# Last attention of an eight-layer block on eight cores: score products of 32 rows at two row positions, another order on ScalarE

## The chip, the cores and the metric

One Trainium2 chip; the kernel runs on 8 of its cores at once, without any exchange between them. A core has five engines with instruction streams of their own: TensorE (PE; its weight loads are shown as PEld), VectorE (DVE), ScalarE (ACT), GpSimd (POOL) and SyncE (SP), which issues the DMAs. The metric is the device time in microseconds of the slowest core, as a median over runs.

## The reference

The input is `x` of 4 x 256 tokens x 256 features. Eight layers follow one another, each of the form `x = x + f(layernorm(x))`: a quantized product, a quantized FFN, an attention on memory tokens, a mixture of experts (MoE), a latent attention, a second MoE, an FFN chosen by token, and last a block with an attention and a MoE of its own. The change is in that last block's attention:

```
xn = _rmsnorm(x, w_ln1)
q = (xn @ Wq.T).reshape(b, s, NUM_HEADS, HEAD_DIM)      # 16 heads of 16
k = (xn @ Wk.T).reshape(b, s, NUM_HEADS, HEAD_DIM)
v = (xn @ Wv.T).reshape(b, s, NUM_HEADS, HEAD_DIM)
attn = jnp.einsum('bqhd,bkhd->bhqk', q, k) * scale
attn = jnp.where(causal[None, None], attn, -jnp.inf)
attn = jax.nn.softmax(attn, axis=-1)
h = jnp.einsum('bhqk,bkhd->bqhd', attn, v).reshape(b, s, hid)
x = residual + h @ Wo.T
```

Behind it come a second RMS norm and an MoE over 8 experts of 512 hidden units, top 2.

## The kernel before

Two cores share one of the 4 sequences: each computes all 256 tokens up to the last block, and there only its own 128 query tokens. All engines' programs are written out by hand, in the order in which they run, and meet through counting semaphores (`pe.wait_ge(sem(...), n)`); no scheduler moves anything.

Heads of 16 numbers are padded to 32 rows (`HP3`), so the 16 heads lie in four sets of 128 rows. `QUADS3` = 4 groups of 4 heads are worked on. PSUM has 8 banks of 128 x 512 numbers: banks 0 and 1 hold the scores of even groups, 2 and 3 those of odd groups, two heads in a bank; 4 and 5 take the turned probabilities, 6 the group's outputs, 7 the sum of the projections.

The steps of the stage, with the names that the text uses:

- Queries and keys i (TensorE, line 1257, `queries_keys`): products with one 128-row set of `Wq3` and `Wk3` into bank 6 or 7. VectorE's query move (line 1896, `move_queries`) writes the queries four times, each copy masked by `own_rows` so that only one head's 32 rows are not zero; ScalarE's key move (line 815, `move_keys`) copies the keys.
- Scores i (line 1269, `scores3`): four products 128 x 128 by 128 x 256, each over all 128 rows, of a masked copy with the same keys. Every float32 product shows as two matmul rows in the trace.
- Maxima i (DVE, line 1781, `row_max3`): mask and row maximum of four heads. Exps i (ACT, line 832, `exp3`). Probabilities i (DVE, line 1914, `probs3`): division by the row sums, into an SBUF tile.
- Turn i (line 1292, `turn_probs3`): eight 128 x 128 transposes into banks 4 and 5. Bank 4 is moved out by VectorE (line 1921), bank 5 by ScalarE (line 840), both `move_turned3`, 128 x 512 each.
- Outputs i (line 1307, `outputs3`): eight products with 32 output columns each, at four column positions, into bank 6. ScalarE moves them (line 821, `move_o3`). Projection i (line 1314, `project3`) adds them times `Wo3` to bank 7, which starts with the residual (lines 899 and 902).

TensorE's order is scores 0, scores 1, values, queries and keys 2 and 3; turn 0, scores 2, outputs 0; turn 1, scores 3, outputs 1, projection 0; turn 2, projection 1; turn 3; outputs 2, projection 2; outputs 3, projection 3. Then nine products with zeros (line 895, `idle_products`), the turned norm, the router (line 1071) and the last MoE (line 1344 and on). Between ScalarE's two first key moves stand casts of weights of the last MoE (line 800, 128 x 1024).

SyncE's program is one queue of DMAs: inputs, weights of the early layers, 14 chunks of MoE weights, then the six loads that `attn3_loaded` counts, then the rest of the chunks, each behind a wait for a free buffer.

## Time and profile before

| | us |
|---|---|
| median of 3 runs | 321.09 (319.29 to 344.86) |
| the profiled execution's own time | 322.36 |
| its span, slowest core (core 2) | 320.5 |
| spans of the 8 cores | 314.1 to 320.5 |
| shares of the chain that ended last (page) | PE 63%, DVE 17%, ACT 7% |
| the last attention on core 2, first queries to last projection | 243.4 to 273.8 |
| the last MoE on core 2, router to end | 277.0 to 320.5 |

Busy shares on core 2: PE 86%, PEld 69%, DVE 61%, ACT 55%, POOL 46%. TensorE's granted clock over the span is 0.963 of full speed on core 2 and 0.989 on cores 1 and 4.

The timeline gives an instruction's start and length; the engine named in brackets behind it is the one that ended its wait. The ends of matmuls are modelled and overlap the next one's start, so a row's length is up to a few tenths longer than what it adds to a row of products; the chain of waits gives the lengths without that overlap. The stretches' column PEclk is the granted clock: 1.00 is 2.4 GHz and 0.50 is 1.2 GHz.

### The profile page before, as it was taken

How to read it: one execution, taken by the hardware profiler on the slowest of the kernel's cores; microseconds unless marked ns; L12 is line 12 of the kernel's file. 1: busy time of each engine (PE TensorE's matmuls, PEld its weight loads, DVE VectorE, ACT ScalarE, POOL GpSimd, SP SyncE). 2: the span in 40 equal slices, each digit the busy share in tenths (PEclk: the TensorE clock that was granted, in tenths of full speed). 3: DMA queues.
4: the chain of work that ended last, by engine and by line, in shares of the span. 5: the costliest groups of instructions: out<-in, count | busy, mean ns of one | idle time of the engine just before them, and what ended most of it. 6: DMA issues, size and time to landing. Idle time of an engine off the chain costs nothing.

```text
span 320.5 us, 5148 instructions; the slowest of 8 cores (314.1 to 320.5 us)
## 1 busy us (share of the span) xinstructions
PE 275.5 (86%) x1768; PEld 222.2 (69%) x1776; DVE 194.0 (61%) x507; ACT 175.8 (55%) x427; POOL 146.5 (46%) x141
## 2 busy tenths in 40 slices
PE   1178898989987789999888999998988978899996
PEld 0134755879855677866677999986966856588885
DVE  4787577976648668582737765574656973542121
ACT  1597556745214647575684666632754752476651
POOL 2000004578306342605097898851928400089970
PEclk9989799999997789999999999999999995999999
DMA  6999920267920000000136564447047000787400
GB/s 165 236 298 329 297 113 1 59 189 197 287 75 2 0 0 2 3 0 2 49 107 190 149 174 157 132 131 265 2 143 250 3 0 0 187 302 250 150 0 16
DMA packets 13564, 39.36 MB, mean 123 GB/s; under 512 B 2603, under 2 KB 4139, under 8 KB 13323
## 3 DMA queue, kind: packets, MB, share of 16 engines
q1 hardware_dynamic: 13539, 39.04, 40.5%
q8 instruction: 14, 0.23, 0.3%
q14 instruction: 11, 0.09, 0.1%
HBM read 38.90 MB, written 0.13 MB: 122 GB/s over the span
## 4 chain that ended last, share of the span: by engine, by line
PE 63%; DVE 17%; ACT 7%; issue 5%; DMA 3%; POOL 3%; SPq 1%; DVEq 0%
PE ps L1093 13%; PE ps L1107 7%; PE ps L1344 7%; PE ps L1186 5%; PE ps L1360 4%; DMA big<-in_w3T 3%; PE ps L1269 2%; PE ps L1230 2%; DVE ps L1781 2%; PE ps L1292 2%; PE ps L1257 2%; PE ps L895 2%; POOL rounded L463 2%; PE ps L1219 2%; DVE big L1850 2%
## 5 line engine op out<-in xcount | busy, mean ns | idle before, releaser
L463 POOL TENSOR_TENSOR rounded<-raw,rounded 128x512 fp32r<-128x512 f32 (+1 forms) x43 | 51.1, 1191 | 37.6 <-ACT rounded L557 37.6
L1093 PE MATMUL ps<-x_hi,rounded 128*128 128x256 f32 x312 | 52.3, 290 | 2.1 <-POOL rounded L463 1.5
L457 POOL TENSOR_TENSOR rstd<-rtmp,neghalf 128x2 f32<-128x2 f32 (+1 forms) x10 | 6.8, 682 | 87.2 <-DVE rtmp L1399 63.4
L1093 PEld LDWEIGHTS ps<-x_hi,rounded 128*128 128x128 f32 x312 | 42.9, 191 | 3.3 <-POOL rounded L463 1.3
L1107 PE MATMUL ps<-rounded 128*128 128x256 f32 x258 | 37.2, 285 | 1.4 <-ACT rounded L692 0.7
L1107 PEld LDWEIGHTS ps<-rounded 128*128 128x128 f32 x258 | 33.5, 191 | 2.3 <-issue 1.9
L704 ACT ACTIVATE big<-ps 128x256 f32<-128x256 f32 x43 | 16.6, 387 | 31.3 <-PE ps L1093 31.2
L469 POOL TENSOR_TENSOR rounded<-raw,rounded 128x256 fp32r<-128x256 f32 x43 | 31.8, 740 | 3.1 <-ACT rounded L563 3.1
L1093 PE MATMUL ps<-x_lo,rounded 128*128 128x256 f32 x156 | 31.5, 283 | 0.0
L557 ACT CAST rounded<-raw 128x512 fp32r<-128x512 f32 (+1 forms) x43 | 25.3, 593 | 0.0
L1093 PEld LDWEIGHTS ps<-x_lo,rounded 128*128 128x128 f32 x156 | 24.3, 191 | 0.1
L539 POOL TENSOR_TENSOR rounded<-big,rounded 128x1024 fp32r<-128x1024 f32 x10 | 23.5, 2379 | 1.2 <-ACT rounded L800 1.2
L1963 DVE SCALAR_TENSOR_TENSOR small<-ps,cw,small 128x256 f32<-128x256 f32 x16 | 7.7, 484 | 26.2 <-ACT small L868 26.1
L895 PE MATMUL ps<-zero,ident 128*128 128x512 bf16 x84 | 22.4, 416 | 0.7 <-issue 0.3
L1344 PE MATMUL ps<-rounded,x_hi 128*128 128x512 f32 x64 | 22.2, 431 | 0.1
L1186 PE MATMUL ps<-KT_hi,rounded 128*128 128x256 f32 x64 | 16.7, 339 | 6.3 <-DVE big L1850 4.0
L764 ACT ACTIVATE ps<-ps,nmx 128x256 f32<-128x256 f32 x32 | 14.3, 446 | 12.6 <-DVE nmx L1781 12.5
L1750 DVE CAST rounded<-ps 128x512 fp32r<-128x512 f32 (+1 forms) x18 | 12.2, 677 | 13.8 <-PE ps L1107 13.5
L1744 DVE TENSOR_TENSOR ps<-ps,big 128x512 f32<-128x512 f32 (+1 forms) x18 | 12.2, 677 | 12.5 <-PE ps L932 8.7
L1781 DVE CUSTOM_DVE_ANT_0 ps<-ps,out 128x256 f32<-128x256 f32 x32 | 12.8, 454 | 10.8 <-PE ps L1186 10.7
L1186 PEld LDWEIGHTS ps<-KT_hi,rounded 128*128 128x128 f32 x64 | 12.6, 226 | 8.9 <-DVE big L1850 5.9
L563 ACT CAST rounded<-raw 128x256 fp32r<-128x256 f32 x43 | 18.0, 418 | 0.0
(309 smaller groups left out, 619.8 us busy)
## 6 DMA issues: line engine op xcount, KB each, us to landing
raw<-in_moe_w SPq DMA_DIRECT2D x35, 384.0 KB, 3.6
big<-in_moe_w SPq DMA_DIRECT2D x10, 768.0 KB, 7.5
raw<-in_moe_w SPq DMA_DIRECT2D x6, 768.0 KB, 7.9
big<-in_Wo SPq DMA_DIRECT2D x1, 2048.0 KB, 15.5
raw<-in_moe_w SPq DMA_DIRECT2D x8, 256.0 KB, 2.7
big<-in_WuqT SPq DMA_DIRECT2D x1, 768.0 KB, 12.9
big<-in_w1T SPq DMA_DIRECT2D x1, 704.0 KB, 8.2
big<-in_w3T SPq DMA_DIRECT2D x1, 704.0 KB, 10.8
```

Of the source, the lines that this page charges most:

```text
L463: G.tensor_tensor(gate_lo[n % GATE_SLOTS][:, 0:width], raw[:, n % RAW, 0:width], gate_hi[n % GATE_SLOTS][:, 0:width].bitcast(F32), ALU.sub ...
L469: G.tensor_tensor(down_lo[n % DOWN_SLOTS], raw[:, n % RAW, gate_width(n):chunk_width(n)], down_hi[n % DOWN_SLOTS].bitcast(F32), ALU.subtra ...
L539: G.tensor_tensor(gu4_lo[u % SPLIT4], unit_parts(u)[0], gu4_hi[u % SPLIT4].bitcast(F32), ALU.subtract).then_inc(sem("gu4_split"), 1)
L557: A.copy(gate_hi[n % GATE_SLOTS][:, 0:width], raw[:, n % RAW, 0:width]).then_inc(sem("gate_hi_made"), 1)
L563: A.copy(down_hi[n % DOWN_SLOTS], raw[:, n % RAW, gate_width(n):chunk_width(n)]).then_inc(sem("down_hi_made"), 1)
L704: ins = A.activation(kept_sg[:, c % KEPT, :], ps[:, bank, 0:T], ACT.Silu)
L895: pe.matmul(ps[:, bank, :], ident16[:, :], zero16[:, :], start=True, stop=True)
L1093: ins = pe.matmul(ps[:, c % GU_BANKS, j * T:(j + 1) * T], w[j][:, k, :], v[:, k, :], start=(i == 0), stop=(i == len(passes) - 1))
L1107: ins = pe.matmul(ps[:, 7, t * D:(t + 1) * D], h[i % 2][:, at:at + P], w, start=False, stop=False, skip_group_check=True)
L1186: ins = pe.matmul(o, q[:, (2 * g + h // 2) % 4, h % 2, tt * P:(tt + 1) * P], k[:, :], start=(j == 0), stop=(j == 2))
L1344: ins = pe.matmul(ps[:, u % SLOT_BANKS4, :], v[:, k, 0:P], w[u % SPLIT4][:, k, :], start=(i == 0), stop=(i == len(passes) - 1))
L1781: ins = V.tensor_tensor_reduce(out=score, in0=score, in1=left_out, scale=-scale, scalar=-3.0 * NEG, op0=ALU.add, op1=ALU.min, accum_out=nm ...
```

## The change

- Scores are products over 32 rows instead of 128: q3 holds one plain copy of the 128 queries' set, and a product reads the 32 rows of one head, of queries and keys alike. Head h of group i stands at row position `2 * (i % 2) + h // 2`, which is also the number of its PSUM bank; the products run in the order 0, 2, 1, 3, so two row positions take turns. A group now takes two heads from each of two sets, so scores 0 needs both sets of keys; so do scores 2.
- Head order changes with it: `v3` is read by `head3`, and `Wo3` comes by 8 DMAs of 32 rows instead of one, in the order of the new groups. `attn3_loaded` now counts 13 loads.
- The query move is a plain 128 x 128 copy instead of a 128 x 512 product with a mask. `own_rows` is still loaded.
- ScalarE moves outputs 0 right behind its part of turn 1, ahead of exps 2.
- ScalarE alone moves both banks of turn 2 (128 x 1024); VectorE does not take part.
- TensorE gets ten products with zeros of 256 columns ahead of turn 2.

The diff, cut to its core:

```diff
-        q3 = [small([P, 4, P]) for _ in range(2)]
+        q3 = [small([P, P]) for _ in range(2)]
...
+        def row_tile3(i, h):
+
+            return 2 * (i % 2) + h // 2
+
+        def head3(i, h):
+
+            return 4 * (2 * (i // 2) + h % 2) + row_tile3(i, h)
...
+            load(own_rows[:, :], "own_rows", "causal_loaded")
             load(causal01[:, :], "causal01", "causal_loaded")
-            load(own_rows[:, :], "own_rows", "causal_loaded")
...
-            for dst, n in ((Wq3, "Wq3"), (Wk3, "Wk3"), (Wv3, "Wv3"), (Wo3, "Wo3")):
+            for dst, n in ((Wq3, "Wq3"), (Wk3, "Wk3"), (Wv3, "Wv3")):
                 load(dst, n, "attn3_loaded")
+            for odd in range(2):
+                for h in range(4):
+                    r = row_tile3(odd, h) * HP3
+                    sp.dma_start(Wo3[h * HP3:(h + 1) * HP3, odd::2, :], a["Wo3"][r:r + HP3, h % 2::2, :]
+                                 ).then_inc(sem("attn3_loaded"), 16)
...
                 act.wait_ge(sem("attn3_q_moved"), i + 1)
                 if i >= 2:
-                    act.wait_ge(sem("attn_s_ready"), QUADS + i - 1)
+                    act.wait_ge(sem("attn_s_ready"), QUADS + 2)
...
-                A.copy(ET[p % 2][:, 4:8, :].rearrange("p j t -> p (j t)"), ps[:, 5, :]).then_inc(sem("attn_et_act"), 1)
+                first = 0 if p == QUADS3 - 2 else 1
+                A.copy(ET[p % 2][:, 4 * first:8, :].rearrange("p j t -> p (j t)"),
+                       ps[:, 4 + first:6, :].rearrange("p a n -> p (a n)")).then_inc(sem("attn_et_act"), 1)
...
             for p in range(QUADS3):
-                if p >= 2:
+                if p >= 3:
                     move_o3(p - 2)
                 if p + 1 == QUADS3 - 1:
                     exp3(p + 1)
                 move_turned3(p)
+                if p == 1:
+                    move_o3(0)
                 if 2 <= p + 1 < QUADS3 - 1:
                     exp3(p + 1)
...
-            pe.wait_ge(sem("attn3_loaded"), 16 * 6)
+            pe.wait_ge(sem("attn3_loaded"), 16 * 13)
...
                 if i >= 2:
                     pe.wait_ge(sem("attn3_p_ready"), i - 1)
-                pe.wait_ge(sem("attn3_k_moved"), i + 1)
-                for h in range(4):
-                    o = head_scores(i, h)
-                    ins = pe.matmul(o, q3[i % 2][:, h, :], k3[i % 2], start=True, stop=True)
+                pe.wait_ge(sem("attn3_k_moved"), 2 * (i // 2) + 2)
+                for h in (0, 2, 1, 3):
+                    rows = slice(row_tile3(i, h) * HP3, (row_tile3(i, h) + 1) * HP3)
+                    ins = pe.matmul(head_scores(i, h), q3[h % 2][rows, :], k3[h % 2][rows, :], start=True, stop=True)
                 ins.then_inc(sem("attn_s_ready"), 1)
 
-            pe.wait_ge(sem("causal_loaded"), 32)
...
+            def moved3(n):
+
+                return n if n <= QUADS3 - 2 else n - 1
+
+            def zeros_on_output(n):
+
+                for _ in range(n):
+                    pe.matmul(ps[:, 7, 0:D], ident16[:, :], zero16[:, 0:D], start=False, stop=False, skip_group_check=True)
+
             def turn_probs3(p):
+                if p == 2:
+                    zeros_on_output(10)
                 pe.wait_ge(sem("attn3_p_ready"), p + 1)
...
-                    pe.wait_ge(sem("attn3_et_dve"), p)
+                    pe.wait_ge(sem("attn3_et_dve"), moved3(p))
...
-                pe.wait_ge(sem("attn3_et_dve"), p + 1)
+                pe.wait_ge(sem("attn3_et_dve"), moved3(p + 1))
...
-                        ins = pe.matmul(ps[h * HP3:(h + 1) * HP3, 6, 0:P], v3[:, c, 4 * p + h, :], ET[p % 2][:, h * KD + c, :],
+                        ins = pe.matmul(ps[h * HP3:(h + 1) * HP3, 6, 0:P], v3[:, c, head3(p, h), :], ET[p % 2][:, h * KD + c, :],
...
                 if i >= 2:
-                    dve.wait_ge(sem("attn_s_ready"), QUADS + i - 1)
-                V.tensor_tensor(q3[i % 2], ps[:, 6 + i % 2, 0:P].unsqueeze(1).to_broadcast([P, 4, P]),
-                                own_rows[:, :].unsqueeze(2).to_broadcast([P, 4, P]), ALU.mult).then_inc(sem("attn3_q_moved"), 1)
+                    dve.wait_ge(sem("attn_s_ready"), QUADS + 2)
+                V.tensor_copy(q3[i % 2], ps[:, 6 + i % 2, 0:P]).then_inc(sem("attn3_q_moved"), 1)
...
                 if p < QUADS3 - 2:
                     move_turned3(p)
-            move_turned3(QUADS3 - 2)
             move_turned3(QUADS3 - 1)
```

ScalarE's order from the moves of turns 0 and 1 to the last output moves. Names: `big` holds the turned probabilities, `ps,es3` are the exps, `small<-ps 128x128` is an output move. Before:

```order
L840 COPY big<-ps 128x512 [waits attn_e_turned] x2
L832 ACTIVATE ps,es3<-ps,nmx 128x256 [waits attn_max_ready]
L832 ACTIVATE ps,es3<-ps,nmx 128x256 x3
L821 COPY small<-ps 128x128 [waits attn_o_done]
L832 ACTIVATE ps,es3<-ps,nmx 128x256 [waits attn_max_ready]
L832 ACTIVATE ps,es3<-ps,nmx 128x256 x3
L840 COPY big<-ps 128x512 [waits attn_o_done,attn_e_turned]
L821 COPY small<-ps 128x128 [waits attn_o_done]
L840 COPY big<-ps 128x512 [waits attn_o_done,attn_e_turned]
L821 COPY small<-ps 128x128 [waits attn3_y_ready,attn_o_done] x2
```

and in the changed kernel:

```order
L854 COPY big<-ps 128x512 [waits attn_e_turned] x2
L834 COPY small<-ps 128x128 [waits attn_o_done]
L845 ACTIVATE ps,es3<-ps,nmx 128x256 [waits attn_max_ready]
L845 ACTIVATE ps,es3<-ps,nmx 128x256 x3
L845 ACTIVATE ps,es3<-ps,nmx 128x256 [waits attn_max_ready]
L845 ACTIVATE ps,es3<-ps,nmx 128x256 x3
L854 COPY big<-ps 128x1024 [waits attn_o_done,attn_e_turned]
L834 COPY small<-ps 128x128 [waits attn_o_done]
L854 COPY big<-ps 128x512 [waits attn_o_done,attn_e_turned]
L834 COPY small<-ps 128x128 [waits attn3_y_ready,attn_o_done] x2
```

The output move that stood between the two groups of exps now stands ahead of both, and the copy behind the exps of group 3 is 128 x 1024 instead of 128 x 512.

TensorE's order from outputs 1 to projection 1 (`ps<-big 32x128` are outputs, `ps<-big,small` a projection, `ps<-ident,big` a turn). Before:

```order
L1307 MATMUL ps<-big 32x128 [waits attn3_oT_ready,attn3_et_dve,attn_et_act]
L1307 MATMUL ps<-big 32x128 x7
L1314 MATMUL ps<-big,small 128x256 [waits attn3_oT_ready]
L1292 MATMUL ps<-ident,big 128x128 [waits attn3_et_dve,attn_et_act,attn3_p_ready]
L1292 MATMUL ps<-ident,big 128x128 x7
L1314 MATMUL ps<-big,small 128x256 [waits attn3_oT_ready]
L1292 MATMUL ps<-ident,big 128x128 [waits attn3_et_dve,attn_et_act,attn3_p_ready]
```

and in the changed kernel:

```order
L1335 MATMUL ps<-big 32x128 [waits attn3_oT_ready,attn3_et_dve,attn_et_act]
L1335 MATMUL ps<-big 32x128 x7
L1342 MATMUL ps<-big,small 128x256 [waits attn3_oT_ready]
L1305 MATMUL ps<-zero16,ident16 128x256 x10
L1320 MATMUL ps<-ident,big 128x128 [waits attn3_et_dve,attn_et_act,attn3_p_ready]
L1320 MATMUL ps<-ident,big 128x128 x7
L1342 MATMUL ps<-big,small 128x256 [waits attn3_oT_ready]
L1320 MATMUL ps<-ident,big 128x128 [waits attn3_et_dve,attn_et_act,attn3_p_ready]
```

Ten products of `zero16` with `ident16`, without a wait of their own, now stand between projection 0 and turn 2.

## Rows read from the trace of the kernel before

**Rows 1.** Timeline, TensorE, core 2: start, length (us), line, tile, count, [idle before, releaser]

```profile
246.34 3.69 PE L1269 MATMUL ps<-small 128*128 128x256 f32 x16
...
254.21 1.04 PE L1292 MATMUL ps<-ident,big 128*128 128x128 f32 x8
...
258.38 1.09 PE L1292 MATMUL ps<-ident,big 128*128 128x128 f32 x8
...
262.23 0.67 PE L1307 MATMUL ps<-big 128*32 128x128 f32 x16 [1.03 <-ACT small L821]
...
264.22 1.97 PE L1292 MATMUL ps<-ident,big 128*128 128x128 f32 x8 [0.69 <-DVE big L1914]
267.03 1.22 PE L1314 MATMUL ps<-big,small 128*128 128x256 f32 x2 [0.84 <-ACT small L821]
268.05 1.91 PE L1292 MATMUL ps<-ident,big 128*128 128x128 f32 x8
...
273.11 0.70 PE L1314 MATMUL ps<-big,small 128*128 128x256 f32 x2 [0.41 <-ACT small L821]
...
276.98 0.58 PE L1071 MATMUL ps<-router,xnT 128*128 128x8 f32 x4 [0.39 <-ACT xnT L574]
```

**Rows 2.** Chain of waits, 246 to 274 us: start us, us, what

```profile
259.47 1.74 PE ps L1269 x8
```

**Rows 3.** Timeline, VectorE, core 2

```profile
245.09 0.69 DVE L1896 TENSOR_TENSOR small<-ps,own_rows 128x512 f32<-128x512 f32 x1 [0.28 <-PE ps L1257]
...
248.34 0.43 DVE L1781 CUSTOM_DVE_ANT_0 ps<-ps,causal 128x256 f32<-128x256 f32 x1 [1.31 <-PE ps L1269]
...
261.23 0.43 DVE L1781 CUSTOM_DVE_ANT_0 ps<-ps,causal 128x256 f32<-128x256 f32 x1 [0.97 <-PE ps L1269]
...
276.58 0.29 DVE L1428 COPY xnT<-ps 128x128 f32<-128x128 f32 x1 [0.49 <-PE ps L887]
```

**Rows 4.** Timeline, TensorE, core 1

```profile
260.26 1.09 PE L1292 MATMUL ps<-ident,big 128*128 128x128 f32 x8 [0.69 <-DVE big L1914]
262.20 0.70 PE L1314 MATMUL ps<-big,small 128*128 128x256 f32 x2 [0.84 <-ACT small L821]
263.10 1.07 PE L1292 MATMUL ps<-ident,big 128*128 128x128 f32 x8 [0.20 <-DVE big L1921]
...
266.88 0.70 PE L1314 MATMUL ps<-big,small 128*128 128x256 f32 x2 [0.42 <-ACT small L821]
267.42 2.10 PE L895 MATMUL ps<-zero,ident 128*128 128x512 bf16 x9
```

**Rows 5.** Stretches of core 2: length, busy us by engine, clock, DMA share, GB/s

```profile
264.30:271.00 6.70, 5.85 (x34) 4.37 (x34) 2.70 (x4) 1.88 (x6) 0.00 (x0) 0.50 0.00 0
```

**Rows 6.** Stretches of core 5, same columns

```profile
258.00:271.50 13.50, 11.83 (x61) 6.77 (x60) 4.16 (x9) 2.46 (x8) 0.55 (x1) 0.50 0.26 69
```

**Rows 7.** Timeline, ScalarE, core 2

```profile
247.06 0.37 ACT L815 COPY small<-ps 128x256 f32<-128x256 f32 x1
...
259.99 0.46 ACT L832 ACTIVATE ps<-ps,nmx 128x256 f32<-128x256 f32 x1
...
261.80 0.28 ACT L821 COPY small<-ps 128x128 f32<-128x128 f32 x1
```

**Rows 8.** Groups by line and shape, 243 to 274 us: busy us, mean ns

```profile
L840 ACT COPY big<-ps 128x512 f32<-128x512 f32 x4 | 2.4, 588 | 7.9 <-PE ps L1292 7.9
...
L800 ACT CAST rounded<-big 128x1024 fp32r<-128x1024 f32 x1 | 1.0, 1048 | 0.0
```

**Rows 9.** Timeline, the DMA queue of SyncE

```profile
75.28 0.43 SPq L390 DMA_DIRECT2D big<-in_Wo  x1
```

**Rows 10.** Waits, DMA queue of SyncE: us in total, times, longest us

```profile
SPq L421 <- POOL rounded L469: 160.2, 33, 69.4
```

**Rows 11.** Timeline, TensorE, core 5

```profile
260.12 1.22 PE L1314 MATMUL ps<-big,small 128*128 128x256 f32 x2 [0.84 <-ACT small L821]
...
272.58 0.58 PE L1071 MATMUL ps<-router,xnT 128*128 128x8 f32 x4 [0.39 <-ACT xnT L574]
```

More of the change, by code:

```diff
@@ L1885, in _ @@
             ch.sync()
-            dve.wait_ge(sem("attn3_loaded"), 16 * 6)
+            dve.wait_ge(sem("attn3_loaded"), 16 * 13)
             normed("attn3", lambda t: V.scalar_tensor_tensor(xn[:, t, :], ps[:, t, 0:D], rstd2[:, t:t + 1], wln1,
```

## The prediction, made before the changed kernel ran

> **What bounds the kernel now.** I read the page first: the slowest core's span is 320.5 us, and TensorE carries 63% of the chain that ended last, VectorE 17%, ScalarE 7% (the table of the section on the profile). These are averages over eight layers. The change touches one stage of 30 us, so I went on to the timelines of the three engines in that stage, on the slowest core (core 2), and to its chain of waits.
>
> The stage has three parts. From 246.34 to 261.2 TensorE is the chain without a gap: scores 0 and 1 take 3.69, and scores 3 take 1.74 of the chain [rows 1, 2]. Then four maxima, the probabilities' division and turn 2 follow one another: the first maximum starts at 261.23 and turn 2 at 264.22 [rows 1, 3]. The third part, from turn 2 to the end of projection 3 (273.11 + 0.71 = 273.8), is short steps that wait for each other.
>
> In the third part something else matters more than any wait. Turn 2 took 1.97 on core 2 and 1.09 on core 1, projection 1 took 1.22 and 0.70, turn 3 took 1.91 and 1.07 [rows 1, 4]. Core 2's granted clock there is 0.50, the 1.2 GHz level, and it is so from about turn 2's start to 271 [rows 5]. Before the fall TensorE had stood idle 1.03 ahead of outputs 1 and 0.69 ahead of turn 2 [rows 1]. Core 1, with the same two idles, kept 2.4 GHz and went from turn 2 to the end of projection 3 in 7.32 (260.26 to 267.58), core 2 in 9.6: 2.3 us for the low clock. On core 5 the clock stayed low for 13.5 us [rows 6]. So each core's end depends on where its clock falls and how long it stays down.
>
> **The change part by part.** The sum goes along core 2.
>
> *Scores.* A group's four products take 1.74 now [rows 2]. With two row positions at a time, the lower bound is half, 0.87; the upper bound is 1.74, no overlap at all. What could stand between is the weight load: still 128 columns for every product. The nearest row is a turn, eight rows that also load 128 columns each and took 1.04 [rows 1], and a group of scores is eight rows too. I take 1.02. That column positions do overlap is seen in the outputs: 16 rows in 0.67 [rows 1], where eight transposes need 1.04.
>
> *Later start.* Scores 0 now wait for both key moves. The second ended at 247.06 + 0.37 = 247.43 [rows 7]. The query move ahead of it falls from 0.69 to the 0.29 of a 128 x 128 copy [rows 3], so 247.03, against a start at 246.34: 0.7 later. Then 0.72 less for the products: the first maximum comes at about 248.3, as now (248.34) [rows 3]. Behind them TensorE has two groups' products saved, 1.44, less the 0.71 of the later start: turn 0 could start 0.7 before its 254.21 [rows 1], at 253.5. I take 253.7, since VectorE's probabilities, up to now hidden behind those products, are only some 0.2 earlier.
>
> *Turn 0 to turn 2.* Turn 1 stood 4.17 behind turn 0, with scores 2 in between, so now 4.17 - 0.72 = 3.45: 257.15. The first maximum of group 3 stood 2.85 behind turn 1, with scores 3 in between, so now 2.13: 259.3. From there to turn 2 it is 2.99 as before [rows 1, 3]: 262.25, 2.0 earlier. Exps 2 must be done by then. ScalarE's output move ahead of them costs 0.28; it starts behind its part of turn 1 (about 258.8), four exps take 1.8 (259.99 to 261.80) [rows 7], and they end near 260.9, just when the fourth maximum of group 3 does. So this move is free by a hair; without that cover it costs 0.3.
>
> *Outputs 0 early.* Outputs 1 no longer wait 1.03 for the output move behind exps 2 [rows 1]; they start near 259.2. That gain isn't on the path, as turn 2 waits for probabilities; it moves idle time to the place ahead of turn 2. Into that go the ten zero products: nine of 512 columns took 2.10 [rows 4], so ten of 256 take 1.2 at 2.4 GHz, 2.4 at 1.2 GHz. Projection 0 ends near 260.4, the zeros at 261.6, ahead of 262.25: hidden. At the lower clock they would end at 262.8 and cost 0.5.
>
> *Turn 2 moved by ScalarE alone.* 128 x 1024 takes 1.05, 128 x 512 takes 0.59 [rows 8]: projection 1, behind the next output move, starts 0.46 later. On core 1 it stood 1.94 behind turn 2 [rows 4], so 2.40. Turn 3 follows about 0.55 behind, at 2.95 instead of 2.84. It costs 0.1 on the path, but opens TensorE's idle ahead of projection 1 from 0.84 to 1.3. From turn 3 to the end of projection 3 core 1 took 4.48 [rows 4].
>
> *Loads.* Seven more DMAs in SyncE's queue at 75 us, 0.43 each by the present one's row [rows 9], are 3 us for the chunk loads behind them. These wait longest 69.4 us for buffers [rows 10], and each is wanted far later, so 0; the cover gone, 3 us. The earlier end of outputs 3 starts the next unit loads earlier, with nothing to collide with.
>
> *The sum.* At 2.4 GHz throughout: 262.25 + 2.95 + 4.48 = 269.7 instead of 273.8, that is 4.1. But the clock. The idle times ahead of turn 2 (about 0.7 with the zeros) and ahead of projection 1 (1.3) now lie on both sides of turn 2 and come to more than the 1.03 and 0.69 that the fall followed. I expect it to fall again, later: behind turn 2, with projection 1 and turn 3 at 1.2 GHz. That costs 0.4 and 0.85 by the rows of core 2 against core 1, about 1.25. The end is then near 270.9, 2.9 earlier. Behind the stage nothing changes: the last MoE stays 43.5 us (277.0 to 320.5). The profiled execution's own 322.36 goes to 319.5. It stands 1.3 above the median of 321.09, which goes to **318.2**.
>
> **Rivals.**
>
> - A, the forecast: clock falls again, later and short. 318.2. Chance 0.40.
> - B, the clock stays up on the late cores: the 4.1 of above, 317.0. For it: core 1 kept it, and the zeros fill 1.2 of idle. Against it: cores 2 and 5 fell, and the second idle is longer than either was. Chance 0.22.
> - C, weight loads show. The load part of a row in a turn is 0.13; if 0.1 of it stands bare in each of four pairs, on top of 0.87, a group takes 1.3. Between A and E turn 2 moves by 2.65 for 0.72 more a group (below), so for 0.28 more it comes 1.0 later: 319.2. Chance 0.12.
> - D, the clock stays down, as on core 5. From projection 1 to the router it took 12.46 there [rows 11]. From 262.25 + 2.40 that gives a router at 277.1, where core 2 has 276.98 [rows 1]: no gain, 321.2. One late core of four is enough, as the slowest decides. Chance 0.14.
> - E, slower: the row positions do not overlap. A group stays at 1.74, all is 0.7 late from the first scores on, and turn 2 comes at 264.9. With the clock as before (9.6) and 0.46 more ahead of projection 1 the end is 275.0, 1.2 later: 322.3. For it: no row of this kernel shows row positions. It decides from about 1.45 us a group on. Chance 0.08.
>
> The Trainium skill, TensorEngine Tiling, Key Properties, says that a change of tiling mode drains TensorE. Scores would change it twice a group. The outputs, which change it as well, show no gap; this would only add a tenth or so to each group.
>
> **How the numbers follow.** The prediction is A's, 318.2. Rivals B (317.0) and C (319.2) lie near it; D (321.2) must be in the range, and E (322.3) is left out, with the 0.04 that no case holds. Where the clock falls moves a run by a us or more (before: 319.29, 321.09, and 322.36 profiled), so the range goes from 1.0 below B to 0.6 above D: 316.0 to 321.8. Two per cent, about what a measurement of this kernel can tell from no change, is 6.4 us. Even B with scores at the lower bound gives under 5, so faster by over 2% has 0.03; slower by over 2% would need E and a clock that stays down on top, 0.02; within 2% has 0.95.
>
> **What would show it.** Scores: 4 products (8 rows) in about 1.0 us instead of 1.74, scores 0 starting 0.7 later in the stage, and turn 2 on core 2 15.2 behind the start of scores 0 instead of 17.9 (246.34 to 264.22). Outputs 1 without the wait for line 821's move, zeros ended before the probabilities. The turn-2 copy at 1.05 and projection 1 at 2.4 behind turn 2. The clock: one low stretch behind turn 2 on most cores. The forecast fails if a group takes over 1.45, if the zeros hold turn 2 up, or if the low stretch reaches the idle products on a late core.

## The result, and the profile after

The changed kernel took 316.97 us (median of 12 runs, 315.47 to 319.20), the kernel before, in runs on the same chips, 320.03 (12 runs). The ratio is 0.9908, with a 95% interval of 0.9882 to 0.9934: 2.9 us faster, less than 2%, but clearly not nothing. In some executions, whatever the kernel, the cores of one die show a lower granted clock over much of the span and take some per cent longer; the ratios are of executions without that (one kernel below has too few for a ratio), the medians of all. The profiled execution took 316.89, its slowest core (core 0) 315.1. Beside the profiled 322.36 of before that is 5.5 less. Not all of that is the change: core 2 started the stage's first queries at 243.41 before, core 0 starts them at 240.91 now, after the same work in both kernels. 2.5 of the 5.5 lie there, and 2.8 in the stage.

The start of the stage before (timeline, TensorE, core 2 of the kernel before):

```profile
243.41 2.88 PE L1257 MATMUL ps<-xnT,big 128*128 128x128 f32 x16 [0.52 <-ACT xnT L574]
```

So I read all places from the first queries on, and call "the stage" what lies between them and the router of the last MoE: 33.57 on core 2 before, with the router's row in [rows 1]. The same timeline of the changed kernel, core 0, answers to [rows 1]:

```profile
240.91 2.88 PE L1274 MATMUL ps<-xnT,big 128*128 128x128 f32 x16 [0.52 <-ACT xnT L587]
244.67 1.16 PE L1287 MATMUL ps<-small 32*128 32x256 f32 x16 [0.88 <-ACT small L828]
245.76 1.99 PE L1294 MATMUL ps<-big,xnT 128*128 128x256 f32 x8
...
250.96 1.09 PE L1320 MATMUL ps<-ident,big 128*128 128x128 f32 x8 [0.59 <-DVE big L1941]
251.99 1.13 PE L1287 MATMUL ps<-small 32*128 32x256 f32 x8
252.95 0.27 PE L916 MATMUL ps<-zero,ones 1*128 1x256 bf16 x1
...
254.38 1.09 PE L1320 MATMUL ps<-ident,big 128*128 128x128 f32 x8
...
256.46 0.66 PE L1335 MATMUL ps<-big 128*32 128x128 f32 x16
...
257.59 1.25 PE L1305 MATMUL ps<-zero,ident 128*128 128x256 bf16 x10
259.69 1.10 PE L1320 MATMUL ps<-ident,big 128*128 128x128 f32 x8 [0.84 <-DVE big L1941]
262.05 1.22 PE L1342 MATMUL ps<-big,small 128*128 128x256 f32 x2 [1.27 <-ACT small L834]
263.06 1.91 PE L1320 MATMUL ps<-ident,big 128*128 128x128 f32 x8
...
271.70 0.58 PE L1088 MATMUL ps<-router,xnT 128*128 128x8 f32 x4 [0.39 <-ACT xnT L587]
```

Four things are to be seen. Scores 0 and 1, sixteen rows, take 1.16 where they took 3.69. Ahead of turn 0 TensorE now waits 0.59 for the probabilities; before it waited for nothing there. Outputs 1 have no wait, the zeros end at 258.84, and 0.84 of idle time is left ahead of turn 2. And projection 1 and turn 3 ran at half speed here. The windows of this core say how long, and how the last MoE stands:

```profile
core 0: us, PE busy (x) PEld busy (x) DVE busy (x) ACT busy (x) POOL busy (x), PEclk, DMA share, GB/s
240.91:271.70 30.79, 25.54 (x200) 18.21 (x201) 18.36 (x57) 16.27 (x50) 7.77 (x5) 0.94 0.12 41
261.79:265.19 3.40, 3.14 (x18) 2.52 (x22) 0.17 (x1) 0.38 (x3) 0.00 (x0) 0.51 0.02 5
271.70:315.10 43.40, 40.72 (x197) 33.37 (x197) 12.08 (x33) 23.52 (x47) 28.49 (x12) 1.00 0.44 153
```

The low stretch is 3.4 us, from 2.1 behind turn 2, where [rows 5, 6] had 6.7 and 13.5. Core 3 ran the same rows at 2.4 GHz (timeline, TensorE, core 3):

```profile
260.62 1.09 PE L1320 MATMUL ps<-ident,big 128*128 128x128 f32 x8 [0.84 <-DVE big L1941]
262.99 0.70 PE L1342 MATMUL ps<-big,small 128*128 128x256 f32 x2 [1.27 <-ACT small L834]
263.52 1.04 PE L1320 MATMUL ps<-ident,big 128*128 128x128 f32 x8
```

Everything else in the stage is alike on the eight cores to 0.05 us, so the stages of each of these two kernels have two or three lengths, by where the clock falls (one profiled execution of each kernel, all in us):

| | scores 0 to turn 2 | stage, clock never low | stage on the eight cores | mean |
|---|---|---|---|---|
| before | 17.88 | 31.28 (1 core) | 33.4 to 33.6 (5 cores), 35.8 (2 cores) | 33.80 |
| changed | 15.02 | 29.30 (4 cores) | 30.75 to 30.79 (4 cores) | 30.04 |

At full clock the path is 1.98 shorter; the rest of the 3.76 between the means is less time at the low clock. VectorE, core 0, answers to [rows 3]: the second query move, the first maximum, then the last of group 3's maxima and the reciprocal with which the division of group 2's probabilities begins.

```profile
243.83 0.29 DVE L1924 COPY small<-ps 128x128 f32<-128x128 f32 x1 [0.95 <-PE ps L1274]
245.84 0.43 DVE L1809 CUSTOM_DVE_ANT_0 ps<-ps,causal 128x256 f32<-128x256 f32 x1 [1.72 <-PE ps L1287]
...
258.08 0.14 DVE L1809 DVE_READ_ACCUMULATOR2_ANT nmx<- 128x1 f32 x1
258.20 0.18 DVE L1939 RECIPROCAL rs<-es 128x4 f32<-128x4 f32 x1
```

The same reciprocal in the kernel before, VectorE, core 2:

```profile
262.73 0.17 DVE L1912 RECIPROCAL rs<-es 128x4 f32<-128x4 f32 x1
```

ScalarE, core 0 of the changed kernel, answers to [rows 7, 8]: the second key move, the end of exps 2, and turn 2's copy:

```profile
244.15 0.37 ACT L828 COPY small<-ps 128x256 f32<-128x256 f32 x1
...
257.86 0.23 ACT L845 ACTIVATION_READ_ACCUMULATOR ps<-ps,nmx 128x1 f32 x1
...
260.82 1.01 ACT L854 COPY big<-ps 128x1024 f32<-128x1024 f32 x1 [0.64 <-PE ps L1320]
```

### The profile page after: what moved, and what is told of

Its sections match the earlier page's. It is cut to its first block, busy times and chain, and to the rows that moved or that the text cites. A ratio compares the mean times of both kernels' runs of the same rounds, so it can differ in the third digit from the quotient of the medians.

```text
span 315.1 us, 5173 instructions; the slowest of 8 cores (310.9 to 315.1 us)
## 1 busy us (share of the span) xinstructions
PE 270.9 (86%) x1778; PEld 218.0 (69%) x1786; DVE 191.3 (61%) x506; ACT 175.9 (56%) x427; POOL 146.4 (46%) x141
## 4 chain that ended last, share of the span: by engine, by line
PE 61%; DVE 17%; ACT 9%; issue 5%; POOL 3%; DMA 3%; SPq 1%; DVEq 0%
PE ps L1110 14%; PE ps L1124 8%; PE ps L1372 7%; PE ps L1203 5%; PE ps L1388 4%; DMA big<-in_w3T 3%; DVE ps L1809 3%; PE ps L1247 2%; PE ps L919 2%; POOL rounded L476 2%; PE ps L1236 2%; ACT big L624 2%; DVE big L1878 2%; PE ps L1320 2%; PE ps L949 2%
## 5 line engine op out<-in xcount | busy, mean ns | idle before, releaser
L1110 PEld LDWEIGHTS ps<-x_hi,rounded 128*128 128x128 f32 x312 | 43.5, 193 | 3.4 <-POOL rounded L476 1.3
L1110 PE MATMUL ps<-x_lo,rounded 128*128 128x256 f32 x156 | 31.7, 285 | 0.0
L1778 DVE CAST rounded<-ps 128x512 fp32r<-128x512 f32 (+1 forms) x18 | 12.2, 676 | 13.8 <-PE ps L1124 13.5
```

The costliest lines, as they stand in the source:

```text
L1110: ins = pe.matmul(ps[:, c % GU_BANKS, j * T:(j + 1) * T], w[j][:, k, :], v[:, k, :], start=(i == 0), stop=(i == len(passes) - 1))
```

## The experiments

Stage lengths are those of the eight cores of one profiled execution of each kernel. Each run's ratio is to the kernel before on its own chip; the intervals are 0.2 to 0.4% wide to each side, so between two variants the stage tells more than the time.

**The parts apart.** The row positions alone: ScalarE's order, turn 2's shared move and TensorE's row without zeros as before. Against the changed kernel:

```diff
-                first = 0 if p == QUADS3 - 2 else 1
+                first = 1
...
-                if p >= 3:
+                if p >= 2:
                     move_o3(p - 2)
...
-                if p == 1:
-                    move_o3(0)
...
-                if p == 2:
-                    zeros_on_output(10)
```

> The kernel before with only the row positions (short scores, head order, plain query copy, Wo3 in 8 loads); ScalarE's order, the shared move of turn 2 and TensorE's lack of zeros are as before. Theory 1 (the row positions bring the gain, the rest guards it): turn 2 comes about 15.2 us behind the start of scores 0, as in the changed kernel, but outputs 1 again wait for the output move behind exps 2, so TensorE idles about 2 us ahead of outputs 1 and the clock falls earlier and on more cores. Time 318.0 to 319.0, 1 to 2 us below before, 1 to 2 above the changed kernel. Theory 2 (the row positions are all of it): 317.0, as the changed kernel. Theory 3 (the gain is ScalarE's order and the zeros): 320.0, as before.

Measured: 317.71 us, ratio 0.9930 (0.9904 to 0.9956). All eight cores have a stage of 29.96 to 30.12, mean 30.05, and on all of them the clock falls 1.3 to 2.0 ahead of turn 2, for 3.4 us. Turn 2 stands 15.3 to 15.6 behind scores 0 (17.88 before), so the row positions alone bring it forward, as theory 1 has it; the time is 0.3 below that theory's range. Timeline, TensorE, core 2 of that kernel:

```profile
258.49 0.96 PE L1331 MATMUL ps<-big 128*32 128x128 f32 x16 [1.69 <-ACT small L834]
...
260.40 1.90 PE L1316 MATMUL ps<-ident,big 128*128 128x128 f32 x8
```

Then the other half alone: scores over 128 rows as before, with ScalarE's new order, its sole move of turn 2, and the zeros (against the kernel before):

```diff
-                if p >= 2:
+                if p >= 3:
                     move_o3(p - 2)
...
                 move_turned3(p)
+                if p == 1:
+                    move_o3(0)
...
+                if p == 2:
+                    zeros_on_output(10)
```

> The kernel before with its scores over 128 rows, plus ScalarE's new order, turn 2 moved by ScalarE alone and the ten zero products. Theory 1: turn 2 stays 17.9 us behind the start of scores 0, outputs 1 lose their wait, the idle time ahead of turn 2 shrinks from 0.69 + 1.03 to about 0.5, projection 1 stands 2.4 behind turn 2. The clock falls behind turn 2 or not at all. Time 318.5 to 319.5. Theory 2: 320.0, no change. Theory 3: 317.0.

Measured: 318.14 us, ratio 0.9950 (0.9929 to 0.9971). The stage is 31.30 to 31.32 on every core and the clock is low on none. That is the length that one core of before had, where the clock did not fall (31.28). So this half shortens nothing at full clock; what it saved is the low stretches. Timeline, TensorE, core 2 of that kernel, with the idle times around turn 2:

```profile
258.74 1.09 PE L1307 MATMUL ps<-ident,big 128*128 128x128 f32 x8 [0.71 <-DVE big L1929]
261.10 0.70 PE L1329 MATMUL ps<-big,small 128*128 128x256 f32 x2 [1.27 <-ACT small L821]
```

By the mean stage the two halves do not add up: alone they save 3.75 and 2.49, together 3.76, so on top of the row positions the other edits bought nothing there. The times, 0.7%, 0.5% and 0.9% with intervals that overlap, can't decide it.

**The zeros.** The changed kernel without the two lines `if p == 2: zeros_on_output(10)`:

> The changed kernel without the ten zero products. The path's order is the same; TensorE idles 2.1 us ahead of turn 2 instead of 0.84. Theory 1 (the zeros hold the clock through turn 2): the clock falls before or within turn 2 on more cores, so turn 2, projection 1 and turn 3 run at 1.2 GHz: 317.5 to 318.5, up to 1 us above the changed kernel. Rival (the clock falls behind turn 2 anyway, because of the idle time there): 317.0, no difference.

Measured: 318.51 us, ratio 0.9945 (0.9920 to 0.9971); on six cores the clock falls just ahead of turn 2, for 6.8 us, and the stage is 31.7 to 31.8; on the other two it falls 2.1 and 2.8 behind turn 2, for 3.4 us, and the stage is 30.7. Timeline, TensorE, core 6 of that kernel:

```profile
260.25 1.97 PE L1318 MATMUL ps<-ident,big 128*128 128x128 f32 x8 [1.93 <-DVE big L1939]
263.49 1.22 PE L1340 MATMUL ps<-big,small 128*128 128x256 f32 x2 [1.27 <-ACT small L834]
264.51 1.92 PE L1318 MATMUL ps<-ident,big 128*128 128x128 f32 x8
```

With outputs 0 early and no zeros, 1.93 of idle time stands in one piece ahead of turn 2. The mean stage is 31.48, worse than with the row positions alone. The counterpart, zeros kept and outputs 0's move back behind exps 2:

```diff
-                if p >= 3:
+                if p >= 2:
                     move_o3(p - 2)
...
-                if p == 1:
-                    move_o3(0)
```

> The changed kernel with the first outputs' move back behind the third group's exps; the ten zero products stay. Theory 1 (the earlier move is there so that the zeros fit ahead of turn 2): outputs 1 wait about 1 us again, projection 0 starts 1.0 ahead of the time at which the probabilities are there, the zeros end 0.8 behind it: turn 2 comes 16.0 to 16.1 behind scores 0 instead of 15.0, with no idle time ahead of it; the clock does not fall behind it; 317.0 to 318.2. Rival S (the move ahead only shifts idle time; the zeros slip in anyway, or the exps come earlier and bring the probabilities with them): 15.0 to 15.3, and 316.5 to 317.0.

Measured: 318.38 us, ratio 0.9953 (0.9926 to 0.9980), a stage of 31.63 to 31.68 on all cores. Timeline, TensorE, core 4 of that kernel:

```profile
258.61 0.67 PE L1333 MATMUL ps<-big 128*32 128x128 f32 x16 [1.69 <-ACT small L834]
...
260.12 2.34 PE L1303 MATMUL ps<-zero,ident 128*128 128x256 bf16 x10
262.25 1.29 PE L1318 MATMUL ps<-ident,big 128*128 128x128 f32 x8
```

Behind the wait of 1.69 the clock is low on all eight cores by about the start of the zeros; here they take 2.34 and hold turn 2 up: it stands 16.8 to 17.4 behind scores 0, not the 16.0 that I had expected with the clock up. So the early move and the zeros need each other. Either one alone makes the mean stage about 1.5 longer than neither (31.48 and 31.65 against the 30.05 of the row positions alone, which also share turn 2's move; that is worth 0.15, as the next run shows).

**The move by ScalarE alone.** Turn 2 shared again, the rest of the change kept (`first = 1`, and VectorE's `move_turned3(QUADS3 - 2)` back):

> The changed kernel with turn 2 moved by ScalarE and VectorE together, 128 x 512 each, as before. Theory 1 (ScalarE alone costs 0.06 on the path, and lengthens TensorE's idle ahead of projection 1): projection 1 at 1.94 behind turn 2 instead of 2.36, turn 3 at 2.84 instead of 2.90; the clock falls no more often than now; 316.0 to 316.9. Rival R (the move by ScalarE alone is what keeps VectorE free for the probabilities of group 3 or keeps the clock from falling long): turn 3 later than 2.90 or a low stretch of 6.8 us instead of 3.4, 317.5 to 318.5.

Measured: 318.27 us, ratio 0.9936 (0.9903 to 0.9969), which can't be told from the changed kernel's. The stage is 29.12 to 29.15 on three cores and 30.4 to 30.5 on five. Timeline, TensorE, core 3 of that kernel:

```profile
260.31 1.09 PE L1320 MATMUL ps<-ident,big 128*128 128x128 f32 x8 [0.85 <-DVE big L1941]
262.25 0.70 PE L1342 MATMUL ps<-big,small 128*128 128x256 f32 x2 [0.84 <-ACT small L834]
263.02 1.07 PE L1320 MATMUL ps<-ident,big 128*128 128x128 f32 x8
```

Turn 3 comes 2.71 behind turn 2 instead of 2.90: ScalarE alone costs 0.19 there and 0.15 of the stage, and no guard of the clock is seen in it (five cores with a fall here, four there).

**Which products overlap.** Order of a group's products 0, 1, 2, 3, so that products of one row position stand next to each other:

```diff
-                for h in (0, 2, 1, 3):
+                for h in (0, 1, 2, 3):
```

> The changed kernel with a group's four score products in the order of heads 0, 1, 2, 3: two products of the same row position stand next to each other, where the change alternates between positions. Theory 1 (TensorE works its products off in order, and two run side by side only where neighbours have different positions): a group takes three slots of 0.44 instead of two, 1.3 to 1.5 us instead of 1.13; groups 0 and 1 together, five slots where four positions now need about two, 2.2 instead of 1.16; turn 2 comes 15.6 to 16.1 behind scores 0 instead of 15.0, and the time is 0.6 to 1.2 above the changed kernel: 317.6 to 318.2. Rival Q (order within a group is free, as each position has its own queue): 1.13 a group, 15.0, and the time of the changed kernel, 317.0.

And all products on one row position, so that every head gets the scores of one head; the work is the same:

```diff
-                    rows = slice(row_tile3(i, h) * HP3, (row_tile3(i, h) + 1) * HP3)
+                    rows = slice(0, HP3)
```

> The changed kernel with all score products on the first row position (rows 0 to 31 of the queries and keys, so every head gets the score of one head; the amount of work is the same). Theory 1 (the gain comes from products of different row positions that run side by side): nothing overlaps, a group takes 1.7 to 1.8 us instead of 1.13, groups 0 and 1 together 3.5 instead of 1.16, turn 2 comes 17.5 to 18.0 behind scores 0 instead of 15.0, and the time is 2 to 3.5 above the changed kernel: 319 to 321. Rival U (a product over 32 rows is shorter by itself, wherever it stands): 1.13 a group, 15.0 to turn 2, and the time of the changed kernel, 317.0.

Timeline, TensorE, core 1 of the first, the scores 0 and 1 as a whole and the first 0.05 us of them:

```profile
240.36 1.17 PE L1287 MATMUL ps<-small 32*128 32x256 f32 x16 [0.88 <-ACT small L828]
...
240.36 0.52 PE L1287 MATMUL ps<-small 32*128 32x256 f32 x4 [0.88 <-ACT small L828]
```

and core 1 of the second: scores 0 and 1 as a whole, scores 2 with what follows, and again the first 0.05 us of scores 0:

```profile
243.35 3.69 PE L1287 MATMUL ps<-small 32*128 32x256 f32 x16 [0.88 <-ACT small L828]
...
252.46 1.96 PE L1287 MATMUL ps<-small 32*128 32x256 f32 x8
254.26 0.27 PE L916 MATMUL ps<-zero,ones 1*128 1x256 bf16 x1
...
243.35 0.45 PE L1287 MATMUL ps<-small 32*128 32x256 f32 x1 [0.88 <-ACT small L828]
```

The first agrees with the changed kernel in every row of the stage to a few hundredths: turn 2 at 15.04, four cores at 29.3 and four at 30.8 to 30.9 (318.25 us, ratio 0.9929, 0.9890 to 0.9968). The order within a group costs nothing, and rival Q was right, not my theory. Within 0.05 us four rows have started, though the program writes positions 0, 0, 1, 1, 2, 2, 3, 3. In the second kernel one has started, and the next one follows 0.29 later. The trace doesn't name a row's position; that the four are one in each position is worked out from this, and from the third of the four, which carries scores 1's wait for the keys and so is a row of scores 1. A product over 32 rows is as long as one over 128: sixteen rows take 3.69, just as in [rows 1]. So all that the scores gain is the overlap: 3.62 from scores 0 to the values on one position, 1.09 on four (3.3 times); 1.80 a group on one, 0.96 on two (1.9 times).

The second kernel took 322.94 us, ratio 1.0051 (1.0017 to 1.0085), slower than before: turn 2 at 18.36 on three cores and 20.0 on five. On those five the clock fell 3.4 to 3.8 behind the start of scores 0, while TensorE was busy. Windows of core 4 of that kernel, with the columns of those above, over scores 0 and 1 and over what follows:

```profile
241.09:244.40 3.31, 3.31 (x15) 2.85 (x16) 1.31 (x7) 2.08 (x2) 3.31 (x2) 1.00 0.02 5
244.40:248.10 3.70, 3.70 (x10) 2.65 (x9) 1.97 (x10) 3.27 (x14) 0.98 (x1) 0.54 0.00 0
```

**The idle time behind turn 2.** It can be taken away in two ways. First, fill it with eight more zero products ahead of projection 1 (`if p == 1: zeros_on_output(8)` at the head of `project3`):

> The changed kernel with eight more zero products of 256 columns ahead of projection 1, in the 1.27 us in which TensorE waits there; they should take 1.0. Theory 1 (the idle time behind turn 2 is what half of the cores' clock falls upon): no fall on any core, a stage of 29.3 everywhere instead of 29.3 or 30.8, projection 1 at 2.36 behind turn 2; 316.0 to 316.9. Rival V (the clock falls for other reasons, and the added products then run at 1.2 GHz): falls as often as now, and the products end 0.5 behind the output move where it has fallen; stage 30.8 to 31.5 there, 317.0 to 317.8.

```profile
258.78 1.04 PE L1305 MATMUL ps<-zero,ident 128*128 128x256 bf16 x8
260.21 0.70 PE L1344 MATMUL ps<-big,small 128*128 128x256 f32 x2 [0.40 <-ACT small L834]
```

(Timeline, TensorE, core 2.) This kernel has no ratio. Cores 4 and 5, at a mean granted clock of 0.90 over the span, are left out; the six others have 29.29 to 29.32 and no low stretch. Second, move outputs 1 ahead of turn 2's copy on ScalarE, so that projection 1 waits for nothing:

```diff
-                if p >= 3:
-                    move_o3(p - 2)
                 if p + 1 == QUADS3 - 1:
                     exp3(p + 1)
+                    move_o3(1)
                 move_turned3(p)
```

> The changed kernel with ScalarE's move of outputs 1 ahead of its copy of turn 2 instead of behind it. By the trace of the changed kernel projection 1 waits 1.27 us for that move. Theory 1: projection 1 follows turn 2 directly (1.1 behind it instead of 2.36), turn 3 waits only for the 1.05 copy and comes 2.25 behind turn 2 instead of 2.9, 0.65 saved; the 1.27 of idle falls to about 0.4, so the clock falls on fewer cores, which saves up to 1.2 more on the slowest. Time 315.3 to 316.4. Rival (turn 3 waits for the probabilities of group 3 anyway): 317.0.

Measured: 315.66 us, ratio 0.9880 (0.9846 to 0.9914), a stage of 28.65 to 28.70 on all eight cores, no low stretch on any. Timeline, TensorE, core 2 of that kernel:

```profile
256.39 1.09 PE L1319 MATMUL ps<-ident,big 128*128 128x128 f32 x8 [0.84 <-DVE big L1940]
257.32 0.60 PE L1341 MATMUL ps<-big,small 128*128 128x256 f32 x2
258.63 1.06 PE L1319 MATMUL ps<-ident,big 128*128 128x128 f32 x8 [0.71 <-DVE big L1940]
```

and turn 2's copy, ScalarE, core 2:

```profile
257.52 1.01 ACT L854 COPY big<-ps 128x1024 f32<-128x1024 f32 x1 [0.48 <-PE ps L1319]
```

Turn 3 comes 2.24 behind turn 2 instead of 2.90, since it no longer stands behind a projection that waits. Its row names VectorE's probabilities, but they end at 258.36 (257.13 + 1.23, VectorE's timeline) and the copy at 258.53, 0.10 ahead of turn 3. So the copy ends this wait, and the probabilities, the rival's mechanism, come only 0.17 earlier: a faster copy would gain no more than that. The same without the zeros ahead of turn 2:

> The kernel with outputs 1 moved ahead of turn 2's copy, without the ten zero products ahead of turn 2. Theory 1 (the zeros are needed, as without them TensorE is idle for 2 us ahead of turn 2): the clock falls near turn 2 on most cores for 3.4 to 6.8 us, the stage is 30 to 31.2 there instead of 28.66; 316.8 to 318.3. Rival W (the second idle time alone mattered, and it is gone): no fall, 28.66 on every core, and 315.3 to 316.2.

Measured: ratio 0.9858 (0.9815 to 0.9900), six cores at 28.65 to 28.69 without a fall and two at 29.6, where the clock fell 0.2 to 0.3 ahead of turn 2. Rival W was nearer than my theory: with the second idle time gone, the first, of 1.93 us, brings the clock down on two cores, not on most. And with outputs 2 ahead of turn 3 on TensorE, and their move ahead of turn 3's copy:

```diff
+                if p == QUADS3 - 1:
+                    move_o3(2)
                 move_turned3(p)
...
+                if i - 2 == QUADS3 - 1:
+                    outputs3(QUADS3 - 2)
                 turn_probs3(i - 2)
```

> The kernel with outputs 1 moved ahead of turn 2's copy, and on top of it outputs 2 computed ahead of turn 3 on TensorE and moved ahead of turn 3's copy on ScalarE. Theory 1 (behind turn 2 the short steps wait for ScalarE's order, not for VectorE): projections 1 and 2 no longer wait, the clock does not fall on any core, the stage is 28.2 to 28.6 instead of 28.66 with the first step alone; 315.0 to 315.7. Rival T (turn 3 is now held by outputs 2, and its copy by the extra move): turn 3 later than 2.24 behind turn 2 by 0.3 to 0.6, the stage 28.7 to 29.2, 315.7 to 316.3.

Measured: ratio 0.9883 (0.9844 to 0.9923), a stage of 28.41 to 28.45 on all cores. Timeline, TensorE, core 1 of that kernel:

```profile
263.69 0.67 PE L1335 MATMUL ps<-big 128*32 128x128 f32 x16 [0.67 <-ACT big L854]
264.29 1.09 PE L1320 MATMUL ps<-ident,big 128*128 128x128 f32 x8
```

Theory and rival were half right each: turn 3 is 0.56 later, held by outputs 2, and the stage is still 0.25 shorter. The times of these three versions can't be told from each other. By the stage each beats the changed kernel, whose repeat gives the measure:

> The changed kernel once more, beside the three others on the same chip. Every theory: 316.3 to 317.6; a low stretch of 3.4 us behind turn 2 on three to five of the cores, 15.0 from scores 0 to turn 2 on all. A lower or higher share of cores would say that the share is chance.

Measured: ratio 0.9919 (0.9884 to 0.9953), a mean stage of 30.04, four cores at 29.3 and four at 30.8, as in the first execution, on partly other cores.

## Why the prediction was right, and where a step failed

The forecast was 2.9 us off 321.09; measured were 3.06 between the medians, 2.9 by the ratio. The median lies 1.2 below the 318.2 on record, and 1.1 of that is the base: before's median of 12 runs is 320.03, not 321.09. Cases A and B both happened, each on four of the eight cores, and a run ends with the slowest; core 0, the slowest of the profiled execution, had A's fall. That forecast and measurement agree to 0.1 is in part luck: misses within the sum cancel, and how the stage's gain becomes time stays open (below).

- **Scores.** 1.02 a group forecast, 0.96 to 1.06 to the next start measured. The number held, its reason didn't. I took the 128-column weight load as what stands between 0.87 and 1.74. Sixteen rows with sixteen such loads of 0.18 ran in 1.09, so the loads set nothing here. On one position a row starts every 0.22, and a group has four rows on each of its two positions.
- **What failed: "two groups' products saved, 1.44".** Scores 0 and 1 also overlap each other, as they lie on four positions: from scores 0 to the values it took 3.53 before (246.34 to 249.87, TensorE's timeline) and takes 1.09 now, 2.44 saved. Of that, 0.84 went into the later start, 0.11 into the values, and 0.75 into the wait for the probabilities: turn 0 starts 3.37 behind the start of queries and keys 2 (250.96 - 247.59), where it was 2.62 (254.21 - 251.59; the row's 0.59 is counted from a modelled end). Only 0.75 reached turn 0. VectorE sets it now, without a gap from the first maximum at 245.84 to the end of the probabilities at 250.90. Rival C fell on the same rows.
- **Later start.** 0.83 after the first queries' start, not 0.7 (244.67 - 240.91 against 2.93). The key move ended where the sum had it (3.61 against 3.62 behind the first queries); what I left out is 0.15 from its end to the product. The first maximum came at 4.93, as before: the "about 248.3" held, as group 0 is through 1.17 after its start where it took 2.0.
- **Turn 0 to turn 2.** Turn 0 came 0.75 earlier from the first queries on, where I took 0.5. Turn 1 followed 3.42 behind (3.45), the maximum 2.20 (2.13), turn 2 3.11 behind that (2.99). The misses cancel, by luck: turn 2 came 2.03 earlier, forecast 2.0.
- **Exps 2 "free by a hair": they were not.** Before, the reciprocal starts 1.50 behind group 3's first maximum (262.73 - 261.23), with the last read of a maximum; so it does with outputs 0's move back behind exps 2 (258.46 - 256.96, core 4 of that kernel). In the changed kernel it is 1.62 (258.20 - 256.58). Exps 2 end at 258.09 (257.86 + 0.23), 0.11 ahead of it, so it is they that the division waits for. The move ahead of them costs 0.12 on the path, which is all of the 0.12 that turn 2 comes late behind the maximum.
- **Zeros.** 1.25, forecast 1.2, ended 0.84 ahead of turn 2. The case in which they are at the low clock (2.4 forecast, 2.34 measured) was the one without the early move.
- **Turn 2 by ScalarE alone.** 1.01, projection 1 at 2.36 (2.40), turn 3 at 2.90 (2.95). Its cost of 0.1 was 0.19 against the shared move.
- **Clock.** Behind turn 2, over projection 1 and turn 3, for 1.48 (30.78 less 29.30) where I had 1.25. From projection 1 to turn 3 the low clock costs 0.48 (1.01 on core 0, 0.53 on core 3), not 0.4; the rest of the difference lies between turn 3 and projection 2, with outputs 2 in it, which I left out (0.79 instead of 0.66). "On most cores" was half of them, in both executions. The cause that I named, idle time on both sides of turn 2, was tested on one side: with the second idle time filled or gone the clock fell on no core (of six and of eight). With the first at 1.93 and the second as it was, all eight fell; with the first at 1.93 and the second gone, two. No run took the first away alone, and one kernel with both kept its clock (last section), so two idle times of this size are not a sufficient cause.
- **Loads.** Wo3's loads took more than the 3 us of the sum: eight in 5.11, where one took 0.43 (first row, timeline of SyncE's DMA queue, core 0). No cost is seen, as the chunk loads still wait up to 62.1 us for buffers (second row, its waits, beside 69.4 in [rows 10]):

```profile
74.46 5.11 SPq L442 DMA_DIRECT2D big<-in_Wo  x8
```

```profile
SPq L429 <- POOL rounded L482: 150.3, 30, 62.1
```

- **Behind the stage.** 43.4 us, forecast 43.5.
- **Rival E** had nearly the right price, but not its way. Without overlap it gave 322.3, 1.2 slower than before; the kernel with one position is 0.5%, or 1.6 us, slower. The rival had turn 2 about 17.9 behind scores 0 and a clock low behind it; measured were 18.36, or 20.0 where the clock fell over scores 1 and the values, and it stayed up from turn 2 on.
- **Mode changes.** The kernel with one position shows what 32 rows cost instead of 128 without any overlap: from turn 0 to what follows scores 2 it takes 2.84 (251.42 to 254.26, core 1), before 2.73 (254.21 to 256.94, core 2). From turn 1 to outputs 1 it takes 2.95, and 2.75 in the kernel with ScalarE's order alone. So a group's length grows by one or two tenths. The Trainium skill, TensorEngine Tiling, Key Properties, has a drain of TensorE at each change of mode; by that this is the "tenth or so", but no run shows the cause apart.

What stays open: a mean stage shorter by 3.76 became 2.9 of time, and the clock's falls in earlier stages, which differ from run to run, decide which core is the slowest. The profiled run of the kernel with outputs 1 early took 318.15 with a core of 316.4 whose stage was 28.70. How much of a saved microsecond reaches the end was not measured apart from that.

## What to carry to other kernels

Small products are worth spreading over all four row positions, and two groups over different positions run beside each other even when the program writes them one after the other; ask then what was hidden behind them (here VectorE's probabilities, which took back 0.75).

A chain of short steps has two costs, its length and what its gaps do to the clock. Read the stage on every core: the length at full clock and the low stretches are two different results, and an edit can buy one with the other. Two halves that save 2.5 and 3.75 alone saved 3.76 together here. Outputs 0's early move and turn 2's copy by ScalarE alone make the path 0.12 and 0.15 longer, so by an estimate from these rows the row positions alone would have a stage of 29.0 at full clock, against the changed kernel's 29.3; their clock was low for 3.4 us on all eight cores, the changed kernel's on four, and the means came out alike.

Before putting in a filler, ask whether reordering can close the gap. Moving one 0.27 us copy ahead of a 1.01 us copy took 0.64 off the stage at full clock, and the clock fell on no core.

## What the hardware showed that was not expected

- Each row position worked off its own queue of products. In both orders four rows started within 0.05 us, the next four 0.3 later, and then four more every 0.22 (single records of the trace, core 3 of the changed kernel and core 1 of the other order). The third to start carries scores 1's wait for the keys, and the row that reports scores 0 as done is the fourteenth of the sixteen to start, 0.76 behind the first. The Trainium skill, TensorE: Matmul & The Clock Gate, Part 2, Step-by-step, has the weight loads alone pulled ahead and says that "the MATMULs themselves stay in program order"; with positions written 0, 0, 1, 1, 2, 2, 3, 3 a row of scores 1 started third here, ahead of most of scores 0, and the measurement decides. The same page, Part 3, Measured speedup vs the span model, has 3.07 times for four positions with 512 columns; here, with 256 columns, it was 3.3.
- The clock can fall without an idle time just ahead of the fall. On one position, 32 rows of the array, it fell on five of eight cores behind 3.4 to 3.8 us of unbroken products (on core 4 a granted clock of 1.00 over the first 3.31, then 0.54 over 3.70). The 0.88 of idle time ahead of scores 0 is in the changed kernel too, and the clock doesn't fall there.
- In the kernel with ScalarE's order and the 128-row scores TensorE stood idle 0.71 ahead of turn 2 and 1.27 ahead of projection 1, and the clock fell on no core. With 0.84 and 1.27 behind the shorter scores it fell on four of eight. Which of the two differences does it, the 0.13 or the shorter work ahead, was not tried apart.
